# First expert block of a gated transformer: two blocks of two samples become one block of four, and the value clip moves from VectorE to GpSimd

## The chip, the cores and the metric

The kernel runs on one core of a Trainium2 chip. TensorE (PE) multiplies, with its weight loads (PEld) beside it; VectorE (DVE), ScalarE (ACT) and GpSimd (POOL) work on tiles of 128 partitions; SyncE (SP) issues transfers. The metric is device time in microseconds for one execution; lower is better. The time given is the median of the runs shown. A trace is one profiled execution with its own time.

## What is computed

A batch of four samples, 512 tokens of 128 numbers each, passes through four layers of attention and feed-forward with gated residuals. The change touches only the feed-forward of the first layer, a mixture of 8 experts of which each token uses the two with the largest logits. Cut to that:

```python
def swiglu(x):                      # ALPHA 1.702, LIMIT 9.0
    g, v = x[..., 0::2], x[..., 1::2]
    g = clip(g, None, 9.0)
    v = clip(v, -9.0, 9.0)
    return g * sigmoid(1.702 * g) * (v + 1)

gate = xf @ gate_w                              # 8 logits per token
weights, sel = top_k(gate, k=2)
weights = softmax(weights)
h = swiglu(einsum('ecd,td->tec', dense_1_w, xf) + dense_1_b)
y = einsum('edf,tef->ted', dense_2_w, h) + dense_2_b
out = sum over the two chosen experts of weight * y
x = x + tanh(g_ffn[0]) * out        # xf is the layer norm of x
```

The kernel computes every expert for every token and weighs the results, with weight zero for experts not chosen.

## The kernel before

The program is a row of blocks: setup, narrow attention, first experts, self-attention, wide attention, second experts, and so on. A block ends in a barrier of all engines. Inside it each engine runs its own instruction list in order, written out by hand, and waits on semaphores; there is no planner. `Ring` hands out PSUM banks: `fill` waits until a bank was freed, `read` until it is full. Rings `D` and `A` (two banks each) take the gate half and the value half of the first product, `O` (two banks) the second product, `S` (two banks) small things.

`block_experts0` runs `block_experts0_half` twice, for samples 0 and 1 (tiles named e0a) and for samples 2 and 3 (e0b). A half begins with the norm (`Norm`: statistics on DVE, a power on POOL, L286, the norm itself on DVE, L293) and the turning of the tokens (`Turn`: transposes on PE, a high part on ACT, a low part on DVE). The weights of the first product are loaded in four pieces and split into a high part (ACT, L1612) and a low part (POOL, L1631). Then come the logits (24 small matrix products), the two largest of them (DVE, `Gate`), their weights (two sigmoids on ACT) and five DVE instructions that make `comb`, the weight of each expert for each token (L1662 is the last).

The rest of a half is 32 units: 2 samples, 8 experts, 2 slices of 128 hidden features. For unit j:

- PE `hidden(j)`: three products of 512 columns into a `D` bank and three into an `A` bank (L1566 to L1568). `down(j)`, three units later: four products with the second-layer weights into an `O` bank (L1576); two units of one expert share the bank.
- DVE `clip(j)`: the gate half, from PSUM (L1653), issued two units ahead.
- ACT: sigmoid of the clipped gate (L1622), and the value half copied out of PSUM with its bias (L1624).
- POOL: clipped gate times sigmoid (L1634), in place.
- DVE: the value clip, in place in SBUF (L1694), and then `hid`, the product of both (L1699), the input of `down`.
- DVE `combine`, after every second unit: four weighted additions from the `O` bank into `x1` (L1674).

In step j DVE's list is: `combine` of the expert that is complete (in odd steps), `clip(j + 2)`, value clip j, `hid` j. At the start of a sample it copies the weighted second biases into `x1`, and at its end it adds `x1` to x.

`Lead` is the class that other blocks use for norm and turning sample by sample; its four samples write `nh4` and `nl4`.

Of the kernel before, what the change touches and what calls it, by code (L numbers as in the profile page):

```python
# [12 lines left out]
ALU = mybir.AluOpType  # L13
# [3 lines left out]
P = 128  # L17
B, T, D = 4, 512, 128
NT = T // P
PAIR = 4  # L20
# [324 lines left out]
class Lead:  # L345


    def __init__(self, b, name, src, ring):
        self.b, self.core, self.name, self.src, self.ring = b, b.core, name, src, ring
# [40 lines left out]
    def tensor(self, pe, u):  # L390
        pe.wait_ge(self.s_n, u + 1)
        bank = self.ring.fill(pe, (self.name, u))
        for i in range(NT):
            mm = pe.transpose(bank[:, i * P:(i + 1) * P], self.rows(u)[:, i, :], self.core.K("ident"))
        mm.then_inc(self.ring.full, 1)

    def scalar_hi(self, a, u):
        bank = self.ring.read(a, (self.name, u))
        a.activation(self.core.nh4[:, u, :], bank, ACT.Copy).then_inc(self.s_hi, 1)

    def vector_lo(self, v, u):
        bank = self.ring.read(v, (self.name, u))
        v.wait_ge(self.s_hi, u + 1)
        v.tensor_tensor(self.core.nl4[:, u, :], bank, f32(self.core.nh4[:, u, :]), ALU.subtract)\
            .then_inc(self.ring.free, 1)

    def ready(self, pe, u):
        self.ring.done(pe, (self.name, u))
# [1079 lines left out]
def block_experts0_half(core, h):  # L1488


    core.half(h)
    with ExitStack() as mem, Block(core, "e0" + "ab"[h]) as b:
# [14 lines left out]
        acc = core.x1  # L1507
        diff = sb("logit_diff", [P, HALF * NT])
        w01 = sb("weights01", [P, 2, HALF * NT])
        comb = sb("combine", [P, HALF * NT, E0])  # L1510
# [9 lines left out]
        s_wt = b.sem("wt")  # L1520
        s_gc = b.D.free
# [3 lines left out]
        s_t = b.sem("t")  # L1525
# [3 lines left out]
        b1, _ = COL["b1"]  # L1529

# [19 lines left out]
        def _(pe):  # L1550
            turn.tensor(pe)
            bank = b.S.fill(pe, "logits")
            for u in range(HALF):
                turn.ready(pe, u)
                for i in range(NT):
                    k = E0 * (NT * u + i)
                    mm = product_rows(pe, core, bank[:, k:k + E0], "g0", u, i)
            mm.then_inc(b.S.full, 1)
# [21 lines left out]
            def second_biases(pe):  # L1580
                for u in range(HALF):
                    b.S.done(pe, ("wt", u))
                    bank = b.S.fill(pe, ("bias", u))
                    for i in range(NT):
                        mm = pe.matmul(bank[:, i * P:i * P + P], wt[:, NT * u + i, :], b2[:, :], start=True, stop=True)
                    mm.then_inc(b.S.full, 1)

            self_bank = [None]
            hidden(0)
            hidden(1)  # L1590
            hidden(2)

            pe.wait_ge(s_comb, 1)
            pe.wait_ge(s_ld[2], 32)
            for u in range(HALF):
# [12 lines left out]
        def _(a):  # L1608
            turn.scalar(a)
            for c in range(E0 // 2):  # L1610
                a.wait_ge(s_ld[c % 2], 16 * (c // 2 + 1))
                a.activation(wh[:, chunk(c)], raw[:, c % 2, :], ACT.Copy).then_inc(s_wh, 1)  # L1612
                if c == E0 // 2 - 2:
                    a.wait_ge(s_diff, 1)
                    a.activation(w01[:, 0, :], diff[:, :], ACT.Sigmoid)
                    a.activation(w01[:, 1, :], diff[:, :], ACT.Sigmoid, scale=-1.0).then_inc(s_w01, 1)
            a.wait_ge(s_bv, 1)
            for j, (u, e, s) in enumerate(units):
                if j >= 4:
                    a.wait_ge(s_h, j - 3)  # L1620
                b.D.done(a, ("h", j))
                a.activation(sg[:, j % 4, :], gc[:, j % 4, :], ACT.Sigmoid, scale=1.702).then_inc(s_sg, 1)  # L1622
                bank = b.A.read(a, ("h", j))
                a.activation(vc[:, j % 4, :], bank, ACT.Identity, bias=bv[:, e, s:s + 1]).then_inc(b.A.free, 1)  # L1624

        @b.block.gpsimd
        def _(g):
            norm.gpsimd(g)
            for c in range(E0 // 2):
                g.wait_ge(s_wh, c + 1)  # L1630
                g.tensor_tensor(wl[:, chunk(c)], raw[:, c % 2, :], f32(wh[:, chunk(c)]), ALU.subtract).then_inc(s_wl, 1)  # L1631
            for j, (u, e, s) in enumerate(units):
                g.wait_ge(s_sg, j + 1)
                g.tensor_tensor(sg[:, j % 4, :], sg[:, j % 4, :], gc[:, j % 4, :], ALU.mult).then_inc(s_t, 1)  # L1634

        @b.block.vector
        def _(v):
            ch = Chain(v, b.sem("chain"))
            norm.vector_stats(v)
            norm.vector_apply(v)  # L1640
            v.tensor_scalar(bv[:, :, :], core.col[:, b1:b1 + 4 * E0].rearrange("p (e w s) -> p e w s", e=E0, w=2)[:, :, 1, :],
                            1.0, None, ALU.add).then_inc(s_bv, 1)
            turn.vector(v)
            bank = b.S.read(v, "logits")
            ins = v.tensor_copy(lg[:, :, :], bank[:, 0:HALF * NT * E0].rearrange("p (t e) -> p t e", e=E0))
            ins.then_inc(b.S.free, 1)
            b.S.done(v, "logits")
            gate.largest(v, ch, lg)
            v.tensor_tensor(diff[:, :], gate.mx[:, :, 0], gate.mx[:, :, 1], ALU.subtract).then_inc(s_diff, 1)
# [5 lines left out]
            clip(0)  # L1655
            clip(1)
            v.wait_ge(s_w01, 1)
            for k, out in ((0, comb), (1, part)):
                ch.link(gate.one_hot(v, out[:, :, :], k))
                ch.link(v.tensor_tensor(out[:, :, :], out[:, :, :], w01[:, k, :].unsqueeze(2).to_broadcast([P, HALF * NT, E0]),  # L1660
                                        ALU.mult))
            ins = v.tensor_tensor(comb[:, :, :], comb[:, :, :], part[:, :, :], ALU.add)  # L1662
            ins.then_inc(s_comb, 1)
            v.wait_ge(s_comb, 1)

            def combine(u, e):
                bank = b.O.read(v, ("y", u, e))
                if e == 0:
                    src = b.S.read(v, ("bias", u))
                    ins = v.tensor_copy(acc[:, 0:NT, :], src.rearrange("p (t d) -> p t d", t=NT))  # L1670
                    ins.then_inc(b.S.free, 1)
                    b.S.done(v, ("bias", u))
                for i in range(NT):
                    ins = v.scalar_tensor_tensor(acc[:, i, :], bank[:, i * P:i * P + P], comb[:, NT * u + i, e:e + 1],  # L1674
                                                 acc[:, i, :], ALU.mult, ALU.add)
                ins.then_inc(b.O.free, 1)
                b.O.done(v, ("y", u, e))
                if e == E0 - 1:
                    x = core.toks(core.x, u)
                    ch.link(v.scalar_tensor_tensor(x, acc[:, 0:NT, :], core.tg[:, 4:5], x, ALU.mult, ALU.add))  # L1680

            for u in range(HALF):
                bank = b.S.read(v, ("wt", u))
                v.tensor_copy(wt[:, NT * u:NT * u + NT, :], bank[0:E0, :].rearrange("p (t d) -> p t d", t=NT))\
                    .then_inc(b.S.free, 1)
            n = len(units)
# [13 lines left out]
            combine(*units[n - 1][:2])  # L1700
# [146 lines left out]

def block_experts0(core):

    for h in range(2):  # L1850
        block_experts0_half(core, h)

# [959 lines left out]
```

## Time and profile before

| | |
|---|---|
| median of 3 runs | 1605.67 us (1603.92 to 1606.46) |
| profiled execution, its own time | 1603.41 us |
| span of its trace | 1601.8 us |
| mean granted TensorE clock | 0.811 |
| busy over the span: PE, DVE, ACT, POOL | 76%, 62%, 39%, 28% |

The span runs from the first to the last instruction of the trace; the execution's own time is a little longer. A granted clock of 1.00 is 2.4 GHz, 0.50 is 1.2 GHz. Busy shares over the whole span average over stages with different limits, so that what a stage is bound by is read from windows and timelines of that stage. The first expert block lies at about 147 to 371 us.

### The profile page before, as it was taken

What the parts mean: (1) busy time and instruction counts of PE and PEld (TensorE: products, weight loads), DVE (VectorE), ACT (ScalarE), POOL (GpSimd) and SP (SyncE); (2) the same over time, 40 slices, a digit from 0 to 9 for tenths busy, and PEclk for the clock granted to TensorE, in tenths of its full rate; (3) what the DMA queues carried; (4) which work ended last, traced back from release to release, by engine and by line L of the source; (5) the groups of instructions that cost most, each with busy time, mean ns of one, the idle gap of its engine ahead of it and who ended that gap; (6) DMA issues with size and microseconds to landing.
All of it is one profiled execution on the core that took longest, in us unless ns stands there. A gap on an engine that the chain in (4) does not pass through costs nothing. (4 is left out here: it accounts for less than half of the span.)

```text
span 1601.8 us, 19509 instructions
## 1 busy us (share of the span) xinstructions
PE 1223.7 (76%) x6812; PEld 787.6 (49%) x6812; DVE 985.8 (62%) x2407; ACT 624.8 (39%) x1048; POOL 440.7 (28%) x342
## 2 busy tenths in 40 slices
PE   4786996993799973799975795588588977776984
PEld 3343775772444442444434553354466665564433
DVE  2763897898677747677745564555455553566644
ACT  1464443442256542256542353245222221331660
POOL 1222554562035442034442133204210000003112
PEclk8698997996699997689997577767879885776995
DMA  5211002001934100924100720280010000001100
GB/s 170 52 41 61 19 1 79 1 1 48 281 68 91 40 1 1 303 65 112 48 1 14 230 60 1 59 224 20 3 43 16 1 1 1 12 12 39 34 20 26
DMA packets 56655, 92.03 MB, mean 57 GB/s; under 512 B 14255, under 2 KB 19711, under 8 KB 56047
## 3 DMA queue, kind: packets, MB, share of 16 engines
q1 hardware_dynamic: 56559, 90.80, 20.9%
q8 instruction: 54, 0.88, 0.2%
q14 instruction: 42, 0.34, 0.1%
HBM read 56.03 MB, written 27.49 MB: 52 GB/s over the span
## 5 line engine op out<-in xcount | busy, mean ns | idle before, releaser
L286 POOL TENSOR_TENSOR rstd<-var_eps,consts 128x4 f32<-128x4 f32 (+1 forms) x50 | 49.8, 1003 | 470.1 <-DVE var_eps L268 470.1
L311 PE MATMUL banks<-consts,x_norm 128*128 128x128 f32 x144 | 36.0, 405 | 150.9 <-DVE x_norm L293 147.3
L311 PEld LDWEIGHTS banks<-consts,x_norm 128*128 128x128 f32 x144 | 23.7, 202 | 166.1 <-DVE x_norm L293 158.8
L929 DVE TENSOR_REDUCE s1b_score_max<-banks 128x1 f32<-128x512 f32 x128 | 82.6, 685 | 29.2 <-PE banks L914 28.9
L929 DVE TENSOR_REDUCE s1a_score_max<-banks 128x1 f32<-128x512 f32 x128 | 82.6, 686 | 29.0 <-PE banks L914 28.8
L991 ACT ACTIVATE s1a_weights<-banks 128x512 f32<-128x512 f32 x128 | 70.1, 594 | 49.7 <-PE banks L981 49.1
L991 ACT ACTIVATE s1b_weights<-banks 128x512 f32<-128x512 f32 x128 | 70.1, 594 | 49.6 <-PE banks L981 49.1
L1007 POOL TENSOR_TENSOR s1a_masked<-s1a_weights,consts 128x512 f32<-128x512 f32 x32 | 41.0, 1280 | 118.8 <-ACT s1a_weights L991 118.8
L1007 POOL TENSOR_TENSOR s1b_masked<-s1b_weights,consts 128x512 f32<-128x512 f32 x32 | 41.0, 1280 | 118.4 <-ACT s1b_weights L991 118.4
L317 ACT ACTIVATE normT_hi<-banks 128x512 fp32r<-128x512 f32 x36 | 21.1, 594 | 121.4 <-PE banks L311 121.4
L914 PE MATMUL banks<-s1b_k_stack,s1b_q_stack 96*128 96x512 f32 x128 | 58.2, 470 | 5.0 <-DVE s1b_score_max L929 3.0
L914 PE MATMUL banks<-s1a_k_stack,s1a_q_stack 96*128 96x512 f32 x128 | 58.1, 469 | 4.9 <-DVE s1a_score_max L929 3.1
L1634 POOL TENSOR_TENSOR e0b_gate_sigmoid<-e0b_gate_sigmoid,e0b_gate_clipped 128x512 f32<-128x512 f32 x32 | 47.6, 1488 | 36.3 <-ACT e0b_gate_sigmoid L1622 36.3
L981 PE MATMUL banks<-s1a_q_stack,s1a_k_stack 104*128 104x512 f32 x128 | 57.1, 457 | 0.1
L1634 POOL TENSOR_TENSOR e0a_gate_sigmoid<-e0a_gate_sigmoid,e0a_gate_clipped 128x512 f32<-128x512 f32 x32 | 47.6, 1488 | 34.7 <-ACT e0a_gate_sigmoid L1622 34.7
L981 PE MATMUL banks<-s1b_q_stack,s1b_k_stack 104*128 104x512 f32 x128 | 57.0, 456 | 0.1
L332 PE MATMUL banks<-normT_hi,w_attn_hi 128*128 128x512 f32 x80 | 41.8, 522 | 16.3 <-DVE normT_lo L323 7.6
L981 PEld LDWEIGHTS banks<-s1a_q_stack,s1a_k_stack 104*128 104x128 f32 x128 | 24.3, 194 | 39.1 <-ACT s1a_weights L991 27.0
L981 PEld LDWEIGHTS banks<-s1b_q_stack,s1b_k_stack 104*128 104x128 f32 x128 | 24.3, 194 | 39.1 <-ACT s1b_weights L991 27.0
L516 ACT ACTIVATE L0x_weights<-banks 77x512 f32<-77x512 f32 x64 | 35.1, 588 | 21.0 <-PE banks L508 20.7
L516 ACT ACTIVATE L3x_weights<-banks 77x512 f32<-77x512 f32 x64 | 35.1, 588 | 20.7 <-PE banks L508 20.5
L1576 PE MATMUL banks<-e0a_w,e0a_hidden 128*128 128x128 f32 x256 | 37.2, 290 | 7.1 <-DVE x_inner L1674 6.3
(591 smaller groups left out, 3566.9 us busy)
## 6 DMA issues: line engine op xcount, KB each, us to landing
qk_scratch<-s1a_weights SPq DMA_DIRECT2D x32, 256.0 KB, 3.5
qk_scratch<-s1b_weights SPq DMA_DIRECT2D x32, 256.0 KB, 3.2
s1a_q_stack<-qk_scratch SPq DMA_DIRECT2D x24, 256.0 KB, 4.5
s1a_k_stack<-qk_scratch SPq DMA_DIRECT2D x24, 256.0 KB, 6.7
s1b_q_stack<-qk_scratch SPq DMA_DIRECT2D x24, 256.0 KB, 4.5
s1b_k_stack<-qk_scratch SPq DMA_DIRECT2D x24, 256.0 KB, 6.4
w1a_q_stack<-qk_scratch SPq DMA_DIRECT2D x24, 256.0 KB, 4.4
w1b_q_stack<-qk_scratch SPq DMA_DIRECT2D x24, 256.0 KB, 4.5
```

What stands on the lines that cost most here:

```text
L286: g.tensor_tensor(c.rstd[0:p, a], c.ve[0:p, a], c.K("half", 0, self.each, p), ALU.pow).then_inc(self.s_rstd, 1)
L311: mm = pe.transpose(bank[:, t * P:(t + 1) * P], self.core.n[:, NT * u + t, :], self.core.K("ident"))
L317: a.activation(self.core.nh[:, u, :], bank, ACT.Copy).then_inc(self.s_hi, 1)
L332: pe.matmul(out, core.W(w, 1, a, b), core.nh[:, u, :], start=True, stop=False)
L516: a.activation(self.t.p[0:self.keys, i % 3, lane, :], bank[0:self.keys, :], ACT.Exp, scale=self.scale)\
L914: mm = pe.matmul(bank, self.q(n)[0:STK, lane, tok], self.key_stack(n, lane, STK, slice(0, T)), start=True, stop=True)
L929: ins = v.tensor_reduce(self.t.mx[:, n % 2, t, lane:lane + 1], bank, AX, ALU.max)
L981: pe.matmul(bank[0:self.keys, :], self.key_stack(n, lane, STKM, cols), self.q(n)[0:STKM, 0 if self.narrow else lane, :], start=True, stop= ...
L991: a.activation(self.t.p[0:self.keys, i % 3, lane, :], bank[0:self.keys, :], ACT.Exp, scale=self.scale)\
L1007: g.tensor_tensor(self.t.pm[:, i % 2, :, :], self.t.p[:, i % 3, :, kt * P:(kt + 1) * P], self.core.K("mask").unsqueeze(1).to_broadcast([P, ...
L1576: mm = pe.matmul(self_bank[0][:, i * P:i * P + P], hid[:, j % 3, i * P:i * P + P], w2[:, 2 * e + s, :], start=s == 0 and i == 0, stop=s == ...
L1634: g.tensor_tensor(sg[:, j % 4, :], sg[:, j % 4, :], gc[:, j % 4, :], ALU.mult).then_inc(s_t, 1)
```

## The change

Both halves become one block `e0` with 64 units, four samples in one go. `Norm` and `Turn` give way to `Lead`, whose transposes go to ring `D` for samples 0 and 1 and to ring `S` for samples 2 and 3. Norm, turning, logits, choice and weights of samples 2 and 3 are placed between the units: statistics in DVE's steps 4 and 7, the norm in 6 and 9, low parts in 9 and 12, logits and choice in 15, weights in 18, turned weights in 21 and 22, second biases in 25 and 26; PE, ACT and POOL have their parts at units near these. The second biases of samples 0 and 1, which PE made in one go beside unit 3, follow units 4 and 5, and DVE copies them in its steps 2 and 3. The value clip leaves DVE's list and stands in POOL's, behind the gate product, with a wait for ACT's copy; `hid` waits for it. The first-layer weights are loaded and split once. Cut to its core:

```diff
-    def __init__(self, b, name, src, ring):
+    def __init__(self, b, name, src, ring, later=None):
...
+        self.rings = [ring, ring, later or ring, later or ring]
...
-def block_experts0_half(core, h):
+def block_experts0(core):
...
-    core.half(h)
-    with ExitStack() as mem, Block(core, "e0" + "ab"[h]) as b:
+    core.half(None)
+    with ExitStack() as mem, Block(core, "e0") as b:
...
-        norm = Norm(b, "norm", core.x, core.n)
-        turn = Turn(b, "turn", norm)
+        lead = Lead(b, "lead", core.x, b.D, b.S)
...
-        units = [(u, e, s) for u in range(HALF) for e in range(E0) for s in range(2)]
+        units = [(u, e, s) for u in range(PAIR) for e in range(E0) for s in range(2)]
...
         @b.block.tensor
...
-            for j in range(3, len(units) + 3):
-                if j < len(units):
+            turned_weights(0)
+            turned_weights(1)
+            for j in range(3, n_units + 3):
+                if j < n_units:
                     hidden(j)
-                if j == 3:
-                    second_biases(pe)
+                if j in (4, 5):
+                    second_biases(j - 4)
+                if j in (10, 13):
+                    lead.tensor(pe, 2 + (j > 10))
+                if j == 16:
+                    logits(1)
+                if j in (22, 23):
+                    turned_weights(j - 20)
+                if j in (26, 27):
+                    second_biases(j - 24)
                 down(j - 3)
 
         @b.block.scalar
...
+                if j in (10, 13):
+                    lead.scalar_hi(a, 2 + (j > 10))
+                if j == 18:
+                    weights01(1)
 
         @b.block.gpsimd
...
             for j, (u, e, s) in enumerate(units):
+                if j in (5, 8):
+                    lead.gpsimd(g, 2 + (j > 5))
                 g.wait_ge(s_sg, j + 1)
-                g.tensor_tensor(sg[:, j % 4, :], sg[:, j % 4, :], gc[:, j % 4, :], ALU.mult).then_inc(s_t, 1)
+                g.tensor_tensor(sg[:, j % 4, :], sg[:, j % 4, :], gc[:, j % 4, :], ALU.mult)
+                b.A.done(g, ("h", j))
+                g.tensor_scalar(vc[:, j % 4, :], vc[:, j % 4, :], -8.0, 10.0, ALU.max, ALU.min).then_inc(s_vc, 1)
 
         @b.block.vector
...
+            def turned_weights(u):
+                bank = b.S.read(v, ("wt", u))
+                if u >= HALF:
+                    b.S.read(v, ("bias", u - HALF))
+                k = NT * (u % HALF)
+                v.tensor_copy(wt[:, k:k + NT, :], bank[0:E0, :].rearrange("p (t d) -> p t d", t=NT)).then_inc(b.S.free, 1)
+
+            def second_biases(u):
+                bank = b.S.read(v, ("bias", u))
+                v.tensor_copy(acc(u), bank.rearrange("p (t d) -> p t d", t=NT)).then_inc(b.S.free, 1)
...
-            for j in range(n + 3):
+            for j in range(n_units + 3):
                 if j >= 4 and units[j - 4][2]:
                     combine(*units[j - 4][:2])
-                if j + 2 < n:
+                if j + 2 < n_units:
                     clip(j + 2)
-                if j < n:
-                    b.A.done(v, ("h", j))
-                    v.tensor_scalar(vc[:, j % 4, :], vc[:, j % 4, :], -8.0, 10.0, ALU.max, ALU.min).then_inc(s_vc, 1)
+                if j in (2, 3):
+                    second_biases(j - 2)
+                if j in (4, 7):
+                    lead.vector_stats(v, 2 + (j > 4))
+                if j in (6, 9):
+                    lead.vector_apply(v, 2 + (j > 6))
+                if j in (9, 12):
+                    lead.vector_lo(v, 2 + (j > 9))
+                if j == 15:
+                    logits(1)
+                    choose(1)
+                if j == 18:
+                    combined(1)
+                if j in (21, 22):
+                    turned_weights(j - 19)
+                if j in (25, 26):
+                    second_biases(j - 23)
+                if j < n_units:
                     v.wait_ge(s_vc, j + 1)
-                    v.wait_ge(s_t, j + 1)
                     if j >= 3:
                         wait_y(v, j - 3)
                     v.tensor_tensor(hid[:, j % 3, :], sg[:, j % 4, :], vc[:, j % 4, :], ALU.mult).then_inc(s_h, 1)
...
-def block_experts0(core):
-
-    for h in range(2):
-        block_experts0_half(core, h)
```

## Rows read from the trace of the kernel before

**Rows 1.** Windows: stretch, length, busy PE PEld DVE ACT POOL (instructions), clock, DMA share, GB/s.

```profile
200.00:210.00 10.00, 9.60 (x57) 7.93 (x56) 9.59 (x21) 4.84 (x8) 6.04 (x5) 1.00 0.01 2
220.00:230.00 10.00, 8.34 (x49) 6.54 (x48) 9.65 (x19) 3.81 (x7) 5.18 (x4) 1.00 0.01 2
```

**Rows 2.** Timeline of DVE, `hid` alone: start, duration, engine, line, operation [idle before].

```profile
172.26 0.69 DVE L1699 TENSOR_TENSOR e0a_hidden<-e0a_gate_sigmoid,e0a_value 128x512 f32<-128x512 f32 x1
...
252.70 0.69 DVE L1699 TENSOR_TENSOR e0a_hidden<-e0a_gate_sigmoid,e0a_value 128x512 f32<-128x512 f32 x1
...
284.45 0.69 DVE L1699 TENSOR_TENSOR e0b_hidden<-e0b_gate_sigmoid,e0b_value 128x512 f32<-128x512 f32 x1
...
365.80 0.69 DVE L1699 TENSOR_TENSOR e0b_hidden<-e0b_gate_sigmoid,e0b_value 128x512 f32<-128x512 f32 x1
```

**Rows 3.** Timeline of one pair of units, 199 to 205 us.

```profile
199.20 1.12 DVE L1674 SCALAR_TENSOR_TENSOR x_inner<-banks,e0a_combine,x_inner 128x128 f32<-128x128 f32 x4
...
200.38 1.16 PE L1576 MATMUL banks<-e0a_w,e0a_hidden 128*128 128x128 f32 x8 [0.21 <-DVE x_inner L1674]
...
201.29 0.48 PE L1566 MATMUL banks<-normT_hi,e0a_w_hi 128*128 128x512 f32 x1
...
201.91 1.41 POOL L1634 TENSOR_TENSOR e0a_gate_sigmoid<-e0a_gate_sigmoid,e0a_gate_clipped 128x512 f32<-128x512 f32 x1 [1.48 <-ACT e0a_gate_sigmoid L1622]
...
202.27 0.75 DVE L1653 TENSOR_SCALAR e0a_gate_clipped<-banks,cols 128x512 f32<-128x512 f32 x1
...
202.94 0.66 DVE L1694 TENSOR_SCALAR e0a_value<-e0a_value 128x512 f32<-128x512 f32 x1
...
203.63 0.69 DVE L1699 TENSOR_TENSOR e0a_hidden<-e0a_gate_sigmoid,e0a_value 128x512 f32<-128x512 f32 x1
...
203.82 1.65 POOL L1634 TENSOR_TENSOR e0a_gate_sigmoid<-e0a_gate_sigmoid,e0a_gate_clipped 128x512 f32<-128x512 f32 x1 [0.50 <-ACT e0a_gate_sigmoid L1622]
...
204.24 1.12 DVE L1674 SCALAR_TENSOR_TENSOR x_inner<-banks,e0a_combine,x_inner 128x128 f32<-128x128 f32 x4
```

**Rows 4.** Timeline of PE: the first product of three units in a row.

```profile
174.51 0.48 PE L1566 MATMUL banks<-normT_hi,e0a_w_hi 128*128 128x512 f32 x1
...
178.38 0.48 PE L1566 MATMUL banks<-normT_hi,e0a_w_hi 128*128 128x512 f32 x1
...
180.66 0.47 PE L1566 MATMUL banks<-normT_hi,e0a_w_hi 128*128 128x512 f32 x1
```

**Rows 5.** Timeline of POOL and DVE at 174 us.

```profile
174.36 1.28 POOL L1634 TENSOR_TENSOR e0a_gate_sigmoid<-e0a_gate_sigmoid,e0a_gate_clipped 128x512 f32<-128x512 f32 x1 [0.28 <-ACT e0a_gate_sigmoid L1622]
174.40 1.78 DVE L1699 TENSOR_TENSOR e0a_hidden<-e0a_gate_sigmoid,e0a_value 128x512 f32<-128x512 f32 x1
```

**Rows 6.** Instructions of line 570: duration in ns, minimum/median/maximum.

```profile
L570 POOL TENSOR_SCALAR L0x_sums<-L0x_sums x3: 620/621/621, 86.5 to 127.6; 128x512 f32<-128x512 f32 x3
```

**Rows 7.** Timeline: gating of the first half, and a `Lead` in the next block.

```profile
159.70 0.23 DVE L1645 COPY e0a_logits<-banks 128x64 f32<-128x64 f32 x1 [4.35 <-PE banks L342]
...
162.18 0.75 DVE L1653 TENSOR_SCALAR e0a_gate_clipped<-banks,cols 128x512 f32<-128x512 f32 x1
...
164.41 0.70 DVE L1734 TENSOR_TENSOR e0a_combine<-consts,e0a_largest_at_f 128x64 f32<-128x64 f32 x1
...
168.01 1.19 DVE L1662 TENSOR_TENSOR e0a_combine<-e0a_combine,e0a_combine_part 128x64 f32<-128x64 f32 x1
...
371.73 0.87 DVE L254 BATCH_NORM_STATS2 bn_stats<-x_res 128x6 f32<-128x128 f32 x4 [1.09 <-PEq L233]
...
373.13 0.86 DVE L254 BATCH_NORM_STATS2 bn_stats<-x_res 128x6 f32<-128x128 f32 x4
373.30 1.01 POOL L286 TENSOR_TENSOR rstd<-var_eps,consts 128x4 f32<-128x4 f32 x1 [10.04 <-DVE var_eps L268]
...
374.52 1.11 DVE L293 TENSOR_SCALAR x_norm<-x_res,mean_var,rstd 128x128 f32<-128x128 f32 x4
```

**Rows 8.** Instructions of line 293 on one input: duration in ns, minimum/median/maximum.

```profile
L293 DVE TENSOR_SCALAR x_norm<-s1a_x_out,mean_var,rstd x8: 333/334/2360, 579.6 to 597.8; 128x128 f32<-128x128 f32 x8
```

More of the change, by code:

```diff
@@ L391, in tensor @@
         pe.wait_ge(self.s_n, u + 1)
[L392 removed]
+        bank = self.rings[u].fill(pe, (self.name, u))
         for i in range(NT):
             mm = pe.transpose(bank[:, i * P:(i + 1) * P], self.rows(u)[:, i, :], self.core.K("ident"))
[L395 removed]
+        mm.then_inc(self.rings[u].full, 1)
     def scalar_hi(self, a, u):
[L398 removed]
+        bank = self.rings[u].read(a, (self.name, u))
         a.activation(self.core.nh4[:, u, :], bank, ACT.Copy).then_inc(self.s_hi, 1)
     def vector_lo(self, v, u):
[L402 removed]
+        bank = self.rings[u].read(v, (self.name, u))
         v.wait_ge(self.s_hi, u + 1)
         v.tensor_tensor(self.core.nl4[:, u, :], bank, f32(self.core.nh4[:, u, :]), ALU.subtract)\
[L405 removed]
+            .then_inc(self.rings[u].free, 1)
     def ready(self, pe, u):
[L408 removed]
+        self.rings[u].done(pe, (self.name, u))
 class Attend:
@@ L1550, in _, with logits @@
         def _(pe):
[L1551 to L1558, printed above, removed]
+            def logits(h):
+                bank = b.S.fill(pe, ("logits", h))
+                for u in range(HALF * h, HALF * h + HALF):
+                    lead.ready(pe, u)
+                    for i in range(NT):
+                        k = E0 * (NT * (u % HALF) + i)
+                        mm = product_rows(pe, core, bank[:, k:k + E0], "g0", u, i)
+                mm.then_inc(b.S.full, 1)
             def hidden(j):
@@ L1578, in down @@
                 mm.then_inc(b.O.full if s else s_y, 1)
[L1580 to L1595, printed above, removed]
+            def turned_weights(u):
+                pe.wait_ge(s_comb, u // HALF + 1)
                 bank = b.S.fill(pe, ("wt", u))
@@ L1599, in _ @@
                 mm.then_inc(b.S.full, 1)
-            for j in range(3, len(units) + 3):
-                if j < len(units):
-                    hidden(j)
-                if j == 3:
-                    second_biases(pe)
+            def second_biases(u):
+                b.S.done(pe, ("wt", u))
+                bank = b.S.fill(pe, ("bias", u))
+                for i in range(NT):
+                    mm = pe.matmul(bank[:, i * P:i * P + P], wt[:, NT * (u % HALF) + i, :], b2[:, :], start=True, stop=True)
+                mm.then_inc(b.S.full, 1)
+            self_bank = [None]
+            lead.tensor(pe, 0)
+            lead.tensor(pe, 1)
+            logits(0)
+            hidden(0)
+            hidden(1)
+            hidden(2)
+            pe.wait_ge(s_ld[2], 32)
+            turned_weights(0)
+            turned_weights(1)
+            for j in range(3, n_units + 3):
+                if j < n_units:
+                    hidden(j)
+                if j in (4, 5):
[8 more added lines that the diff above has]
+                    second_biases(j - 24)
                 down(j - 3)
@@ L1608, in _, with weights01 @@
         def _(a):
-            turn.scalar(a)
+            def weights01(h):
+                a.wait_ge(s_diff, h + 1)
+                a.activation(w01[:, 0, :], diff[:, :], ACT.Sigmoid)
+                a.activation(w01[:, 1, :], diff[:, :], ACT.Sigmoid, scale=-1.0).then_inc(s_w01, 1)
+            lead.scalar_hi(a, 0)
+            lead.scalar_hi(a, 1)
             for c in range(E0 // 2):
@@ L1638, in _, with logits, choose, combined @@
             ch = Chain(v, b.sem("chain"))
[L1639 to L1649, printed above, removed]
+            def logits(h):
+                bank = b.S.read(v, ("logits", h))
+                v.tensor_copy(lg[:, :, :], bank[:, 0:HALF * NT * E0].rearrange("p (t e) -> p t e", e=E0))\
+                    .then_inc(b.S.free, 1)
+                b.S.done(v, ("logits", h))
+            def choose(h):
+                gate.largest(v, ch, lg)
+                v.tensor_tensor(diff[:, :], gate.mx[:, :, 0], gate.mx[:, :, 1], ALU.subtract).then_inc(s_diff, 1)
+            def combined(h):
+                to = comb[:, HALF * NT * h:HALF * NT * (h + 1), :]
+                v.wait_ge(s_w01, h + 1)
+                for k, out in ((0, to), (1, part[:, :, :])):
+                    ch.link(gate.one_hot(v, out, k))
+                    ch.link(v.tensor_tensor(out, out, w01[:, k, :].unsqueeze(2).to_broadcast([P, HALF * NT, E0]), ALU.mult))
+                v.tensor_tensor(to, to, part[:, :, :], ALU.add).then_inc(s_comb, 1)
+            def turned_weights(u):
+                bank = b.S.read(v, ("wt", u))
[3 more added lines that the diff above has]
+                v.tensor_copy(wt[:, k:k + NT, :], bank[0:E0, :].rearrange("p (t d) -> p t d", t=NT)).then_inc(b.S.free, 1)
+            def second_biases(u):
+                bank = b.S.read(v, ("bias", u))
+                v.tensor_copy(acc(u), bank.rearrange("p (t d) -> p t d", t=NT)).then_inc(b.S.free, 1)
             def clip(j):
@@ L1653, in clip @@
                 v.tensor_scalar(gc[:, j % 4, :], bank, bias1(e, 0, s), 9.0, ALU.add, ALU.min).then_inc(b.D.free, 1)
[L1655 to L1664, printed above, removed]
             def combine(u, e):
@@ L1668, in combine @@
                 if e == 0:
-                    src = b.S.read(v, ("bias", u))
-                    ins = v.tensor_copy(acc[:, 0:NT, :], src.rearrange("p (t d) -> p t d", t=NT))
-                    ins.then_inc(b.S.free, 1)
+                    v.wait_ge(s_comb, u // HALF + 1)
                     b.S.done(v, ("bias", u))
                 for i in range(NT):
-                    ins = v.scalar_tensor_tensor(acc[:, i, :], bank[:, i * P:i * P + P], comb[:, NT * u + i, e:e + 1],
-                                                 acc[:, i, :], ALU.mult, ALU.add)
+                    ins = v.scalar_tensor_tensor(acc(u)[:, i, :], bank[:, i * P:i * P + P], comb[:, NT * u + i, e:e + 1],
+                                                 acc(u)[:, i, :], ALU.mult, ALU.add)
                 ins.then_inc(b.O.free, 1)
@@ L1679, in combine @@
                     x = core.toks(core.x, u)
[L1680 to L1686, printed above, removed]
-            for j in range(n + 3):
+                    v.scalar_tensor_tensor(x, acc(u), core.tg[:, 4:5], x, ALU.mult, ALU.add)
+            lead.vector_stats(v, 0)
+            lead.vector_stats(v, 1)
+            lead.vector_apply(v, 0)
+            lead.vector_apply(v, 1)
+            v.tensor_scalar(bv[:, :, :], core.col[:, b1:b1 + 4 * E0].rearrange("p (e w s) -> p e w s", e=E0, w=2)[:, :, 1, :],
+                            1.0, None, ALU.add).then_inc(s_bv, 1)
+            lead.vector_lo(v, 0)
+            lead.vector_lo(v, 1)
+            logits(0)
+            choose(0)
+            clip(0)
+            clip(1)
+            combined(0)
+            turned_weights(0)
+            turned_weights(1)
+            for j in range(n_units + 3):
                 if j >= 4 and units[j - 4][2]:
                     combine(*units[j - 4][:2])
-                if j + 2 < n:
+                if j + 2 < n_units:
                     clip(j + 2)
-                if j < n:
-                    b.A.done(v, ("h", j))
-                    v.tensor_scalar(vc[:, j % 4, :], vc[:, j % 4, :], -8.0, 10.0, ALU.max, ALU.min).then_inc(s_vc, 1)
+                if j in (2, 3):
[16 more added lines that the diff above has]
+                if j < n_units:
                     v.wait_ge(s_vc, j + 1)
-                    v.wait_ge(s_t, j + 1)
                     if j >= 3:
```

19 lines of the change are left out of this document (8 added, 11 removed).

## The prediction

> **What bounds the kernel now.** I began with busy time by stretch, because a share over the whole span mixes nine stages. In the middle of the first half's expert block the vector engine is busy 9.59 of 10 us and the tensor engine 9.60, at a granted clock of 1.00, the 2.4 GHz level [rows 1]. Two engines that are both full have to be separated by what waits last, so I read the timeline of one pair of units next.
>
> First the size of the thing. Each unit ends in one product `hid` (L1699); its starts count the units. They run from 172.26 to 252.70 in the first half and from 284.45 to 365.80 in the second [rows 2]. So the 64 units take 365.80 - 172.26 = **193.54 us**, and 284.45 - 252.70 = 31.75 of these lie between the last unit of one half and the first of the other: tail, barrier, norm, turning, logits, first-layer weights loaded and split again, ramp. In that gap the units stand still.
>
> Then one pair (two units of one expert), which repeats every 204.24 - 199.20 = 5.04 us, 2.52 per unit [rows 3]. The reader is to follow the chain: the four combines end at 200.32 and free an output bank; the product with the second-layer weights (L1576) of a later unit starts at 200.38 and takes 0.91 until the next first layer at 201.29; its gate half is complete 0.98 later, when the gate clip starts at 202.27; clip 0.67, value clip 0.69, `hid` 0.61, and at 204.24 the next combines. 1.12 + 0.06 + 0.91 + 0.98 + 0.67 + 0.69 + 0.61 = 5.04. The chain closes on itself, through PE for 1.9 and through DVE for 3.1. Inside it the value clip is lengthened: it starts at 202.94 while a POOL product runs to 203.32, and `hid` follows only at 203.63 [rows 3].
>
> **Part by part: the value clip moves to POOL.** It leaves 0.69 of the chain, so a pair would need 5.04 - 0.69 = 4.35. Three floors come next.
>
> PE: an undisturbed unit goes from 178.38 to 180.66, 2.28 [rows 4]; a pair 4.56.
>
> POOL: the gate product takes 1.28 alone [rows 5]; the value clip's nearest row is the same kind of instruction on the same shape on POOL, multiply and add instead of max and min, 0.62 [rows 6]. Together 1.90 a unit, below both. The question is the port. A `hid` begun at 174.40, just behind a POOL product begun at 174.36, lasted 1.78 instead of 0.69 and ended 0.54 after the product's end at 175.64 [rows 5]. The other way round, the product begun at 203.82 lasted 1.65, ending 1.15 after the `hid` that had started first was through at 204.32 [rows 3]. So the two take turns, and a turn behind the other costs 1.15 for the product, 0.54 for `hid`, and by the same 0.13 of overlapped start 0.49 for the POOL clip. The order I expect within a pair: product behind `hid` 1.15, `hid` 0.54, clip behind it 0.49, the next product while DVE combines 1.28, clip 0.62, `hid` 0.54: **4.62 a pair**. The combines and the gate clip read PSUM and pass POOL's work unhindered: 1.12 from 204.24 under the product that runs to 205.47 [rows 3].
>
> The page "Perfetto Trace Analysis" of the Trainium skill, section Optimizing Scalar/DVE Operations, speaks against this edit: the two engines share a read port, so moving work from DVE to GpSimd might not help. By that warning alone the loop would stay at 2.52 a unit and the sum below would come out 9.5 us longer. The trace agrees on the lock, 1.78 for 0.69, and leaves open whether the turns or the chain are longer.
>
> So 4.35, 4.56 and 4.62 stand close. I take the last and two handovers of 0.06 (bank freed at 200.32, product at 200.38), 4.74 a pair, **2.37 a unit**; the bounds are 2.31 below (no handover) and today's 2.52 above, and it stands nearer the lower because each piece of the turn is measured. 63 steps by 2.37 are 149.3 (145.5 to 158.8).
>
> **One block for four samples.** Removed: one tail, one barrier, one load and split of the first-layer weights on SP, ACT and POOL, one ramp; all of it lies in the 31.75 and vanishes with it. The first ramp stays: behind the stall of the first gating a unit took 174.51 to 178.38 = 3.87 instead of 2.28 [rows 4], its matmuls at the lower clock level; two such units cost 3.2.
>
> Moved between the units (on DVE, samples 2 and 3): statistics 1.40 each, from 371.73 to the next sample's at 373.13; norms 1.11 each; logits copied and the two largest found 162.18 - 159.70 = 2.48; weights combined 168.01 + 1.19 - 164.41 = 4.79, which holds waits on POOL already [rows 7]; lower halves, turned weights and second biases are six passes over 512 columns from PSUM, each priced as a gate clip, 0.67 [rows 3]. 2.80 + 2.22 + 2.48 + 4.79 + 4.02 = 16.3. The norms also take turns with POOL: the same line lasts 0.33, at most 2.36, which I read as a turn behind a long POOL pass [rows 8]; eight of them wait between nothing and 1.28 each, and with the product as the longest POOL work I take 0.3 on average, 2.4. Against that DVE has room: of 4.74 it needs 1.16 + 2 x 0.67 + 2 x 0.61 = 3.7, so 0.5 a unit and 11.7 over the 23 steps from 4 to 26; half of it is spent waiting for turns, so 5.8 come back. Net **13** (5 if all room is used and no norm waits, 19 if no room is; every norm behind a whole product would add another 7.8).
>
> The other engines' share of the moved work: PE's transposes and logits fall into the time in which DVE is late anyway; if that cover went they would add a unit or two, 2.3 to 4.6. ACT is busy 4.84 of 10 [rows 1] and hides its four short ones. POOL's two powers, 1.01 each [rows 7], delay one `hid` by about that if they come late; I count them in the 13. No DMA moves past anything: SP issues the same loads once. What waits behind a new wait: POOL's power waits for DVE's statistics with the gate product behind it, and `hid` waits for that; two places, each at most 1.4.
>
> The longest insertions (logits, combining) leave PE dry, and I charge one more unit at the lower clock, 1.6 (0 to 6). At three sample turns a 512-column update of x, as wide as a `hid`, 0.7 each, 2.1 (0 to 4).
>
> **Sum:** 149.3 + 3.2 + 13 + 1.6 + 2.1 = 169.2 against 193.54: **24.3 saved**. Head and tail are taken as they are, within 1. The profiled execution took 1603.41 by its own time (span 1601.8), so 1579.1; the runs' median is 2.26 above it, 1581.4. I say **1580**.
>
> **Rivals.** *All hidden*: POOL's turns fall into waits, the loop runs at 2.31 and the insertions cost 5: 145.5 + 3.2 + 5 = 153.7, 40 saved, 1565. For: PE is nearly full, so DVE's waits may cost nothing. Against: 16.3 of DVE work is many times one unit's room. 0.15.
>
> *Turns take the gain*: `hid` waits for whole products and the loop stays at 2.52, 9.5 more, 1589; with all 19 of insertion 1595. For: the lock rows. Against: the combines lie between two `hid`, and POOL runs on under them. 0.18. It is the warning of the skill's page named above, priced here from rows.
>
> *The POOL clip is slow (the other side)*: if max and min cost on POOL what its product costs, 1.28, the unit grows by 0.66, 63 x 0.66 = 41.6, and the time is 1621. It decides from 0.62 + 24.3 / 63 = 1.01 us per clip on. Against: 0.62 for the same form [rows 6]. 0.04.
>
> *The clock falls (also slower)*: with holes between steps 4 and 26 the lower level stays, 23 x 1.59 = 36.6, about 1615. Against: around the sample turn PE is busy only 8.34 of 10 at 1.00 [rows 1]. 0.03.
>
> **Numbers.** The forecast gets 0.60. The range takes it with the nearer parts of the first two rivals: 1565 to 1596. About 0.2% (3.2 us) is what can be told from no change. Slower holds the last two rivals, 0.07; within 0.2% falls 0.02 from the tail of the turns; faster 0.91.
>
> **What would show it.** Right: one block with one barrier, 64 POOL clips of about 0.62, later units at 2.3 to 2.4, first to last `hid` about 169, the largest holes at steps 15 and 18. Wrong: POOL clips above 1.0; late units at 2.5 with DVE waiting at `hid` for POOL; a clock well under 1.00 between the first and second sample; or DVE's inserted instructions each stretched by a POOL pass so that steps 4 to 26 cost over 20.

## The result, and the profile after

The changed kernel took **1653.49 us** (median of 4 runs, 1652.69 to 1658.56) against 1604.80 for the kernel before beside it: a ratio of 1.0312, 95% interval 1.0285 to 1.0339. It is 3.1% slower, where 1580 and faster had been forecast. The profiled execution has a span of 1651.0, 49.2 longer than before.

First the units again, on the timeline of VectorE: first and last `hid` of the one block.

```profile
171.02 0.67 DVE L1752 TENSOR_TENSOR e_hidden<-e_gate_sigmoid,e_value 128x512 f32<-128x512 f32 x1
...
411.77 0.69 DVE L1752 TENSOR_TENSOR e_hidden<-e_gate_sigmoid,e_value 128x512 f32<-128x512 f32 x1 [2.16 <-issue]
```

The 64 units now take 411.77 - 171.02 = 240.75 us, where both halves with the gap between them took 193.54 [rows 2]. That is 47.2 of the 49.2. Then a window in the late units (columns as in rows 1) and one pair of steps on POOL and DVE:

```profile
320.00:330.00 10.00, 7.45 (x42) 5.69 (x42) 4.29 (x9) 3.63 (x6) 9.64 (x6) 1.00 0.00 0
```

```profile
317.15 1.92 POOL L1657 TENSOR_SCALAR e_value<-e_value 128x512 f32<-128x512 f32 x1
...
319.10 0.69 DVE L1752 TENSOR_TENSOR e_hidden<-e_gate_sigmoid,e_value 128x512 f32<-128x512 f32 x1 [1.32 <-POOL e_value L1657]
319.15 1.77 POOL L1655 TENSOR_TENSOR e_gate_sigmoid<-e_gate_sigmoid,e_gate_clipped 128x512 f32<-128x512 f32 x1
...
320.99 1.92 POOL L1657 TENSOR_SCALAR e_value<-e_value 128x512 f32<-128x512 f32 x1
...
322.94 0.69 DVE L1752 TENSOR_TENSOR e_hidden<-e_gate_sigmoid,e_value 128x512 f32<-128x512 f32 x1 [2.48 <-POOL e_value L1657]
```

The reader is to see that the full engine is now POOL, 9.64 of 10, and that DVE, which was full before [rows 1], is at 4.29 and waits for POOL ahead of `hid`. A unit takes 322.94 - 319.10 = 3.84: the clip 1.92, the product 1.77 because it stands behind the `hid` that began 0.05 ahead of it, and two handovers. The clip had been priced at 0.62 [rows 6]. The groups of the whole stretch from 140 to 430 us say the same (line, engine, operation, tiles; busy us and mean ns of one; idle time before):

```profile
L1657 POOL TENSOR_SCALAR e_value<-e_value 128x512 f32<-128x512 f32 x64 | 125.7, 1964 | 4.3
L1655 POOL TENSOR_TENSOR e_gate_sigmoid<-e_gate_sigmoid,e_gate_clipped 128x512 f32<-128x512 f32 x64 | 107.8, 1684 | 4.9
```

### The profile page after: what moved, and what is told of

Its sections match the earlier page's. It is cut to its first block and busy times, and to the rows that moved or that the text cites. A ratio compares the mean times of both kernels' runs of the same rounds, so it can differ in the third digit from the quotient of the medians.

```text
span 1651.0 us, 19465 instructions
## 1 busy us (share of the span) xinstructions
PE 1240.0 (75%) x6812; PEld 795.8 (48%) x6812; DVE 951.9 (58%) x2342; ACT 620.8 (38%) x1044; POOL 570.5 (35%) x402
## 5 line engine op out<-in xcount | busy, mean ns | idle before, releaser
L311 PE MATMUL banks<-consts,x_norm 128*128 128x128 f32 x128 | 31.6, 400 | 134.7 <-DVE x_norm L293 131.7
L1574 PE MATMUL banks<-e_w,e_hidden 128*128 128x128 f32 x512 | 83.1, 312 | 60.8 <-DVE x_inner L1703 51.1
L1657 POOL TENSOR_SCALAR e_value<-e_value 128x512 f32<-128x512 f32 x64 | 125.7, 1964 | 4.3
L1574 PEld LDWEIGHTS banks<-e_w,e_hidden 128*128 128x128 f32 x512 | 72.6, 216 | 82.0 <-DVE x_inner L1703 62.3
L1655 POOL TENSOR_TENSOR e_gate_sigmoid<-e_gate_sigmoid,e_gate_clipped 128x512 f32<-128x512 f32 x64 | 107.8, 1684 | 4.9
L1636 ACT ACTIVATE e_gate_sigmoid<-e_gate_clipped 128x512 f32<-128x512 f32 x64 | 40.3, 630 | 162.5 <-DVE e_gate_clipped L1695 162.4
L1752 DVE TENSOR_TENSOR e_hidden<-e_gate_sigmoid,e_value 128x512 f32<-128x512 f32 x64 | 47.3, 739 | 91.7 <-POOL e_value L1657 89.5
L1564 PE MATMUL banks<-normT_hi,e_w_hi 128*128 128x512 f32 x128 | 61.7, 482 | 0.7 <-ACT e_value L1638 0.7
L1565 PE MATMUL banks<-normT_lo,e_w_hi 128*128 128x512 f32 x128 | 55.6, 434 | 0.0
L1566 PE MATMUL banks<-normT_hi,e_w_lo 128*128 128x512 f32 x128 | 55.6, 434 | 0.0
```

The costliest lines, as they stand in the source:

```text
L311: mm = pe.transpose(bank[:, t * P:(t + 1) * P], self.core.n[:, NT * u + t, :], self.core.K("ident"))
L1564: pe.matmul(bank, w1(wh, e, what, s), core.nh[:, u, :], start=True, stop=False)
L1565: pe.matmul(bank, w1(wh, e, what, s), core.nl[:, u, :], start=False, stop=False)
L1566: pe.matmul(bank, w1(wl, e, what, s), core.nh[:, u, :], start=False, stop=True).then_inc(ring.full, 1)
L1574: mm = pe.matmul(self_bank[0][:, i * P:i * P + P], hid[:, j % 3, i * P:i * P + P], w2[:, 2 * e + s, :], start=s == 0 and i == 0, stop=s == ...
L1657: g.tensor_scalar(vc[:, j % 4, :], vc[:, j % 4, :], -8.0, 10.0, ALU.max, ALU.min).then_inc(s_vc, 1)
```

## The experiments

Theory A: max then min is slow on GpSimd by itself, 1.92 us, and the rest of the change works about as forecast. Rival B: merging and the gating between the units cost the time. Rival C: any GpSimd instruction at this place is stretched by the port. Ratios are to the kernel before, run on the same chip.

**Merging alone** (`e1_merge_dve`).

```diff
-                b.A.done(g, ("h", j))
-                g.tensor_scalar(vc[:, j % 4, :], vc[:, j % 4, :], -8.0, 10.0, ALU.max, ALU.min).then_inc(s_vc, 1)
...
+                    b.A.done(v, ("h", j))
+                    v.tensor_scalar(vc[:, j % 4, :], vc[:, j % 4, :], -8.0, 10.0, ALU.max, ALU.min).then_inc(s_vc, 1)
```

> The changed kernel with one part undone: one block of 64 units as changed, but the value clip back on VectorE, ahead of hid, as before. Theory A (the clip's form is slow on GpSimd: 1.92 us a piece, and GpSimd sets the unit of 3.84 us): the loss goes away with it, units come at about 2.52 us again, and what is left is the merging alone, 1575 to 1595 us. Rival B (merging and the gating between the units cost the time): still 1640 or more, with holes in VectorE's steps 4 to 26.

Measured: 1593.29 us, ratio 0.9919 (0.9886 to 0.9951). The loss is gone, so B falls: merging gains 0.8%. Late pairs come every 5.04 us as before:

```profile
315.36 0.69 DVE L1754 TENSOR_TENSOR e_hidden<-e_gate_sigmoid,e_value 128x512 f32<-128x512 f32 x1
...
320.40 0.69 DVE L1754 TENSOR_TENSOR e_hidden<-e_gate_sigmoid,e_value 128x512 f32<-128x512 f32 x1
```

**The clip alone** (`e2_halves_pool`): the two halves as before, with the clip in POOL's list as in the change.

> The kernel before with the other part alone: two blocks of 32 units, value clip on GpSimd behind the gate product. Theory A: 62 steps at 3.84 instead of about 2.61 us, some 76 us more, 1670 to 1690 us. Rival B: 1600 to 1610 us.

Measured: 1677.47 us, one run against a median of 1610.27, +67.2; 3.84 us a unit in each half. The time is inside the expected range, the difference 9 under the expected 76, and the sign and place are A's.

**Other operations at the same place** (`e3_pool_muladd`).

```diff
-                g.tensor_scalar(vc[:, j % 4, :], vc[:, j % 4, :], -8.0, 10.0, ALU.max, ALU.min).then_inc(s_vc, 1)
+                g.tensor_scalar(vc[:, j % 4, :], vc[:, j % 4, :], 1.0, 0.0, ALU.mult, ALU.add).then_inc(s_vc, 1)
```

> The changed kernel with the clip's operations exchanged: GpSimd multiplies by 1 and adds 0 instead of max and min, on the same tile at the same place with the same waits; the clip of the value half is left out of the computation. Theory A (max and min are slow, multiply and add are not): the instruction takes 0.6 to 0.8 us, units come at 2.3 to 2.5 us, 1565 to 1595 us. Rival C (any GpSimd instruction at this place is stretched, by the port that it shares with VectorE): it stays near 1.9 us and the time near 1650.

Measured: 1583.53 us, ratio 0.9851 (0.9817 to 0.9885). One line, the same tile, waits and place, and the time is 26.7 us below the kernel before, where the change is 48.7 above: C falls. All clips of this run (ns, minimum/median/maximum), and its late units:

```profile
L1657 POOL TENSOR_SCALAR e_value<-e_value x64: 608/622/1607, 167.9 to 338.9; 128x512 f32<-128x512 f32 x64
```

```profile
294.48 0.62 POOL L1657 TENSOR_SCALAR e_value<-e_value 128x512 f32<-128x512 f32 x1
294.52 1.12 DVE L1752 TENSOR_TENSOR e_hidden<-e_gate_sigmoid,e_value 128x512 f32<-128x512 f32 x1
...
299.08 1.12 DVE L1752 TENSOR_TENSOR e_hidden<-e_gate_sigmoid,e_value 128x512 f32<-128x512 f32 x1
```

A pair takes 4.56, the floor that PE's 2.28 a unit [rows 4] gives.

**The forms by themselves** (`e4_pool_forms`): one more block at the end, in which POOL alone works.

```diff
+                for out, (_, o1, o2, a, c) in zip(outs[k], forms):
+                    g.tensor_scalar(out[:, :], src[:, :], a, c, o1, *([o2] if o2 else []))
+                g.tensor_scalar(half[k][:, :], src[:, 0:T // 2], -8.0, 10.0, ALU.max, ALU.min)
```

> The kernel before with one more block at its end, in which GpSimd alone runs forms on 128 x 512 float32, three times each, while all other engines are idle: max then min, min then max, multiply then add, max, min, add, add then min, max then multiply, max then min on 256 columns, and two-tensor multiply and add. Theory A: max then min takes about 1.9 us here too, multiply then add 0.62; if both operations count, max alone lies between. Rival C: max then min takes 0.6 to 0.7 us when VectorE is idle. 256 columns tell a price per element (about 1.0) from a fixed one (about 1.8).

The first of three rounds on POOL's timeline; the tiles are named after the forms, `turned` is min then max. The other rounds differ by at most 0.01:

```profile
1600.44 1.92 POOL L2716 TENSOR_SCALAR forms_clip<-forms_src 128x512 f32<-128x512 f32 x1 [9.86 <-DVEq L232]
1602.42 0.61 POOL L2716 TENSOR_SCALAR forms_turned<-forms_src 128x512 f32<-128x512 f32 x1
1603.10 0.62 POOL L2716 TENSOR_SCALAR forms_muladd<-forms_src 128x512 f32<-128x512 f32 x1
1603.78 1.49 POOL L2716 TENSOR_SCALAR forms_max<-forms_src 128x512 f32<-128x512 f32 x1
1605.34 1.49 POOL L2716 TENSOR_SCALAR forms_min<-forms_src 128x512 f32<-128x512 f32 x1
...
1608.45 1.93 POOL L2716 TENSOR_SCALAR forms_addmin<-forms_src 128x512 f32<-128x512 f32 x1
...
1612.43 1.07 POOL L2717 TENSOR_SCALAR forms_halfclip<-forms_src 128x256 f32<-128x256 f32 x1
```

With DVE idle the clip takes 1.92 all the same, so the port has no part in this price. What was not expected: min then max, the same clip in the other order, takes 0.61, and one operation alone takes more than these two.

**The other order in the kernel** (`e6_pool_minmax`).

```diff
-                g.tensor_scalar(vc[:, j % 4, :], vc[:, j % 4, :], -8.0, 10.0, ALU.max, ALU.min).then_inc(s_vc, 1)
+                g.tensor_scalar(vc[:, j % 4, :], vc[:, j % 4, :], 10.0, -8.0, ALU.min, ALU.max).then_inc(s_vc, 1)
```

> The changed kernel with the clip's two operations in the other order on GpSimd: min with 10 first, then max with -8, which gives the same values. Theory A2 (the order of the two operations decides, as in the block that ran forms alone, 0.61 against 1.92 us): the clip takes about 0.62 us, late units come at 2.28, and the time is that of the multiply and add run, 1575 to 1592. Rival D (min and max on this tile are slow in place, whatever the order): 1.9 us a clip and 1640 or more.

Measured: 1586.53 us, ratio 0.9885 (0.9857 to 0.9912): the whole change with two operations swapped is 19.1 us below the kernel before, where the change is 48.7 above, so D falls too. Its late pairs take 4.81, where 4.56 had been expected:

```profile
289.70 0.69 DVE L1752 TENSOR_TENSOR e_hidden<-e_gate_sigmoid,e_value 128x512 f32<-128x512 f32 x1
289.85 1.01 POOL L1657 TENSOR_SCALAR e_value<-e_value 128x512 f32<-128x512 f32 x1
...
290.93 1.28 POOL L1655 TENSOR_TENSOR e_gate_sigmoid<-e_gate_sigmoid,e_gate_clipped 128x512 f32<-128x512 f32 x1
...
291.61 1.16 DVE L1752 TENSOR_TENSOR e_hidden<-e_gate_sigmoid,e_value 128x512 f32<-128x512 f32 x1
...
292.29 0.96 POOL L1657 TENSOR_SCALAR e_value<-e_value 128x512 f32<-128x512 f32 x1
...
293.32 1.28 POOL L1655 TENSOR_TENSOR e_gate_sigmoid<-e_gate_sigmoid,e_gate_clipped 128x512 f32<-128x512 f32 x1
...
294.51 0.68 DVE L1752 TENSOR_TENSOR e_hidden<-e_gate_sigmoid,e_value 128x512 f32<-128x512 f32 x1
```

Here the turns cost something: the second `hid` of the pair stands behind a product, 1.16 for 0.69, and 4.35 + 0.47 = 4.82 is the chain without the value clip and with that wait. POOL has no room left in this rhythm either: 1.01 + 1.28 + 0.96 + 1.28 and four handovers of 0.07 make the same 4.81, so which of the two holds the other is not shown. The run with multiply and add fell into another rhythm, in which `hid` waits too, 1.12 for 0.69, and the pair stays at PE's 4.56. Why one run takes the one rhythm and the other the other is open.

**Halves with the cheap clip** (`e8_halves_minmax`): two halves as before, clip on POOL as min then max.

> Two blocks of 32 units as before the change, with the value clip on GpSimd as min then max. If the two parts of the change add up, this is the clip alone: 62 steps at about 2.30 instead of 2.52 us and slow ramps as before, 10 to 16 us below the kernel before, 1590 to 1600. Rival: the chain over VectorE and TensorE closes over another wait and the gain is under 4 us.

Measured: 1591.00 us, ratio 0.9890 (0.9851 to 0.9930). Its late pairs take 4.81 too, 2.40 a unit where 2.30 had been expected. So the cheap clip gains by itself, and merging gains by itself (0.9919); together they give 0.9885, hardly more than either, and the intervals overlap too far to say how much of the sum is lost. In the one trace of each, first to last `hid` takes 193.54 before, 183.24 with merging alone, 186.75 with the cheap clip alone and 178.98 with both: 10.3, 6.8 and 14.6 less, so that there most of the two adds up.

**Gating spread** (`e9_minmax_spread`), on the run with min then max:

```diff
-                if j in (6, 9):
-                    lead.vector_apply(v, 2 + (j > 6))
+                if j in (10, 12, 14, 16):
+                    apply_part(2 + (j > 12), j // 2 % 2)
...
-                if j == 15:
-                    logits(1)
-                    choose(1)
-                if j == 18:
-                    combined(1)
...
+                if j in (30, 32):
+                    combined_part(j > 30)
```

> As the run with min then max, with the gating of samples 2 and 3 spread over VectorE's steps 4 to 36, pieces on even steps where possible, norms in four pieces, logits on TensorE in two, choice and weights in two pieces each. Theory E (the 20 us and more that steps 4 to 26 cost over 2.28 a unit come from pieces longer than the room of one pair): 7 to 14 us below that run, 1567 to 1577. Rival F (each inserted piece costs its own length wherever it stands, VectorE having no room): within 4 us of it.

Measured: 1584.64 us, ratio 0.9863 (0.9836 to 0.9889), 1.9 below the run it is built on and inside the intervals. By the times that is F. The traces, one of each, speak for E: from step 4 to step 37 this run takes 97.09 where the run it is built on takes 104.83, 7.7 less, while all that follows the last `hid`, which this edit does not touch, takes 1238.94 for 1230.96. Between E and F it stays open.

**The clip on ScalarE** (`e5_merge_act`, gating as in the change; `e10_act_spread`, spread gating). The clip leaves POOL's list. The first pass makes 10 minus the smaller of value and 10 (the bias it adds is now 9 minus the column's bias), the second takes this from 18 and cuts at zero, which leaves the clipped value plus 8, and 8 is taken off in `hid`:

```diff
-                a.activation(vc[:, j % 4, :], bank, ACT.Identity, bias=bv[:, e, s:s + 1]).then_inc(b.A.free, 1)
+                a.activation(vr[:, j % 2, :], bank, ACT.Relu, bias=bv[:, e, s:s + 1], scale=-1.0).then_inc(b.A.free, 1)
+                b.A.done(a, ("h", j))
+                a.activation(vc[:, j % 4, :], vr[:, j % 2, :], ACT.Relu, bias=c18[:, 0:1], scale=-1.0).then_inc(s_v2, 1)
...
-                    v.tensor_tensor(hid[:, j % 3, :], sg[:, j % 4, :], vc[:, j % 4, :], ALU.mult).then_inc(s_h, 1)
+                    v.scalar_tensor_tensor(hid[:, j % 3, :], vc[:, j % 4, :], -8.0, sg[:, j % 4, :], ALU.add, ALU.mult).then_inc(s_h, 1)
```

> The spread gating, with the value clip off both engines: ScalarE makes it in two Relu passes, and hid becomes one instruction with two operations on VectorE. GpSimd keeps the gate product alone. Theory G (turns at the port between GpSimd and VectorE are what is left above TensorE's 2.28): 3 to 8 us below the spread run, 1560 to 1572. Rival H (TensorE sets the unit and a third pass on ScalarE lengthens the chain): equal or up to 10 us slower than it.

> The value clip on ScalarE in two Relu passes as in the spread run with ScalarE, but with the gating where the change has it. Theory G (the gain of that run comes from the port alone, not from the spreading): 1568 to 1576. Rival (spreading pays once the port is free): 1577 to 1586, as with min then max on GpSimd.

Measured: spread 1570.30 us, ratio **0.9780** (0.9752 to 0.9808); not spread 1574.00, 0.9813 (0.9784 to 0.9841). Both beat the kernel before and every run with a clip on POOL, so H falls. Spread, the gain over the run with min then max is 14.3 us, more than the 3 to 8 expected; in the traces first to last `hid` is 9.9 shorter, 162.85 for 172.77. Whether spreading adds the last 3.7 us can't be told. In these late units `hid` no longer waits, 0.68 each, and a pair takes 4.56 instead of 4.81, as G has it; but POOL has room again as well, 5.54 of 10 where the spread run with min then max had 9.41, so that the turns at the port are not shown apart from POOL's fullness. Late units of the spread run, 290 to 300 us: PE 10.00 of 10, ACT 8.61, POOL 5.54.

```profile
290.00:300.00 10.00, 10.00 (x64) 8.88 (x63) 8.35 (x20) 8.61 (x14) 5.54 (x5) 1.00 0.01 2
```

**No value clip at all** (`e7_merge_noclip`).

> The changed kernel with no value clip on any engine; the clip of the value half is left out of the computation. It bounds what any place of the clip can give: late units at TensorE's 2.28, and with the gating between the units as changed 1562 to 1578. If it stands within 5 us of the ScalarE run, the ScalarE passes are hidden; if it is over 8 us below, they are not.

Measured: 1576.47 us, ratio 0.9812 (0.9775 to 0.9849), the same as with the clip on ScalarE: there it is hidden.

**More forms alone** (`e11_pool_forms2`).

> More forms on GpSimd alone, 128 x 512 float32, three times each: min then max, max then min, add then multiply, subtract then multiply, multiply then add, multiply twice, multiply alone, min then add, and min then max on 256 columns. If a few pairs of operations have a fast program of their own, min then max and multiply then add show 0.61 to 0.62 again and the others 1.5 to 1.9; if min or multiply in the first place is what is fast, multiply twice and min then add are near 0.62 too. The half-wide one should be near 0.4 if the price is per column.

```profile
1602.29 0.61 POOL L2716 TENSOR_SCALAR forms_minmax<-forms_src 128x512 f32<-128x512 f32 x1 [9.86 <-DVEq L232]
1602.97 1.93 POOL L2716 TENSOR_SCALAR forms_maxmin<-forms_src 128x512 f32<-128x512 f32 x1
1604.96 0.62 POOL L2716 TENSOR_SCALAR forms_addmul<-forms_src 128x512 f32<-128x512 f32 x1
1605.54 1.93 POOL L2716 TENSOR_SCALAR forms_submul<-forms_src 128x512 f32<-128x512 f32 x1
...
1608.03 0.62 POOL L2716 TENSOR_SCALAR forms_mulmul<-forms_src 128x512 f32<-128x512 f32 x1
1608.61 1.50 POOL L2716 TENSOR_SCALAR forms_mul<-forms_src 128x512 f32<-128x512 f32 x1
1610.18 1.93 POOL L2716 TENSOR_SCALAR forms_minadd<-forms_src 128x512 f32<-128x512 f32 x1
1612.17 0.40 POOL L2717 TENSOR_SCALAR forms_halfclip<-forms_src 128x256 f32<-128x256 f32 x1
```

Neither the first nor the second operation decides: min then add is slow and min then max fast, multiply alone slow and multiply twice fast. Certain pairs are fast; that each has a program of its own is a guess.

## Why the prediction was wrong, step by step

**The step that failed** is the price of the value clip on POOL: "the value clip's nearest row is the same kind of instruction on the same shape on POOL, multiply and add instead of max and min, 0.62". It takes 1.92, alone and in the loop. The row was of the same engine, shape and instruction, and of other operations; the sentence names the difference and then passes over it. With it fell the floor of 4.62 a pair, the sum and the range, which had no bound for this price but 0.62.

**The rival had the mechanism**, at a chance of 0.04: "if max and min cost on POOL what its product costs". Its point of decision, 1.01 us a clip, stands on the right side of all runs: 0.62 gives a gain, 1.92 a loss. Its 1621 was too low because it priced the clip at 1.28, the product's time. By its own formula 1.92 gives 63 x 1.30 = 81.9 less 24.3, +57.6; measured are +47.2 in the units. Two things differ. The unit is 3.84 and not 2.37 + 1.30 = 3.67, which adds 10.7. And with POOL as the bound the 19.9 for ramp, gating, clock and sample turns (3.2 + 13 + 1.6 + 2.1) costs nothing: 63 x 3.84 = 241.9 against 240.75.

**The turns at the port** were read rightly in size and wrongly in who pays. The product behind `hid` ends at 320.92, 1.13 after `hid` at 319.79 (forecast 1.15). But I had one product of a pair behind a `hid` and both `hid` behind POOL, 0.54 each. In the changed kernel every late `hid`, released by the clip, starts 0.05 ahead of the next product, so DVE loses nothing and POOL 0.49 a unit. The warning of the Trainium skill, page "Perfetto Trace Analysis", section Optimizing Scalar/DVE Operations, that moving work between these two might not help because of their port, comes true in its outcome; by the runs the port is not the cause of the loss, since the clip takes 1.92 with DVE idle and the same move with min then max gains 1.1% (`e8_halves_minmax`). Of the unit of 3.84 the port holds those 0.49.

**The rest of the sum** can be held against the run with multiply and add, where the clip costs what I had assumed. Its units go from 169.46 to 340.59, 171.1 us against the forecast 169.2, and its time is 1583.5 against 1580. Two terms are off and nearly cancel. The unit comes at 2.28, not 2.37, 5.7 less over 63 steps. The gating cost more than forecast: from step 4 to step 27 that run goes from 181.49 to 257.15, 75.7 for 23 steps, 23.2 above 2.28 a unit, where the forecast had 15.3 for what falls there (13, the unit at the lower clock 1.6, one sample turn 0.7). In the run with min then max the same steps cost 25.0 above its own 2.405 a unit, nothing cancels that, and first to last `hid` takes 178.98, 9.8 above the sum. In the run with multiply and add the largest hole is at step 15, as forecast, and longer: `hid` starts at 214.07 and next at 223.65, since the gate clip waits 4.13 for a first product that stands behind the 24 logit products and eight products of `down` on PE, and only then DVE begins to choose. The granted clock falls in that hole (0.66 as the mean of 215 to 220 us): those eight take 2.06, where eight before the logits take 1.05. I had put PE's share under DVE's lateness; there it comes in front of it.

```profile
208.96 1.05 PE L1574 MATMUL banks<-e_w,e_hidden 128*128 128x128 f32 x8
...
214.07 0.81 DVE L1752 TENSOR_TENSOR e_hidden<-e_gate_sigmoid,e_value 128x512 f32<-128x512 f32 x1
214.80 1.11 DVE L1703 SCALAR_TENSOR_TENSOR x_inner<-banks,e_combine,x_inner 128x128 f32<-128x128 f32 x4
...
216.69 2.06 PE L1574 MATMUL banks<-e_w,e_hidden 128*128 128x128 f32 x8
...
220.05 0.75 DVE L1695 TENSOR_SCALAR e_gate_clipped<-banks,cols 128x512 f32<-128x512 f32 x1 [4.13 <-PE banks L1566]
...
223.65 0.68 DVE L1752 TENSOR_TENSOR e_hidden<-e_gate_sigmoid,e_value 128x512 f32<-128x512 f32 x1
```

**Right:** the chain of 5.04 as today's bound (the run with merging alone keeps it), and the vanished gap. The head came out 1.2 shorter (first `hid` 171.02 for 172.26), where 1 had been allowed. Of the 49.2, 2.0 lie outside the units; the runs of the kernel before spread by more than that.

**The clock** rival names something that happens and does not set the time. In the changed kernel the granted clock is 1.00 in many late stretches and falls in others; the mean from 171 to 412 us is 0.90. A unit takes 3.84 at either, because POOL is full at either:

```profile
310.00:315.00 5.00, 5.00 (x23) 4.35 (x23) 1.54 (x3) 2.41 (x4) 4.85 (x3) 0.68 0.00 0
315.00:320.00 5.00, 3.48 (x19) 2.40 (x18) 3.38 (x8) 1.21 (x2) 4.77 (x4) 1.00 0.00 0
```

The `hid` at 315.27 comes 3.85 after the one at 311.42, and the next, at 319.10, 3.83 after it.

## What to carry to other kernels

A price taken from a row of the same instruction holds only for the same operations in the same order: on GpSimd the pair decides by a factor of three. Before an engine with room is given work, put the exact form alone into a spare block and read its time. And when a chain is full on two engines, count what the third would be at the worst price in sight, not only at the nearest row.

## What the runs showed of the hardware

GpSimd's tensor-scalar on 128 x 512 float32 took 0.61 to 0.62 us for min then max, multiply then add, add then multiply and multiply twice; 1.92 to 1.93 for max then min, max then multiply, add then min, min then add and subtract then multiply; 1.49 to 1.50 for a single max, min, add or multiply. By the runs on 256 columns, a column costs (0.61 - 0.40) / 256 = 0.8 ns in the fast form and (1.92 - 1.07) / 256 = 3.3 ns in the slow one. A second operation that changes nothing can so make the instruction cheaper: multiply twice, with 1.0 as the second factor, took 0.62 where multiply alone took 1.50.
